# The head of an early-fusion block: order of its loads, and which engine prepares the first text group and the weights' low parts

**Trace summary.** The page is one execution under the profiler, slowest core; times in us unless marked ns, Lnnn a source line. Parts: engine busy times, 40 slices in busy tenths (PEclk is TensorE's granted clock), DMA queues, the critical chain, the costliest instruction groups (busy, mean ns, idle before and its releaser), DMA issues.

```text
span 128.8 us, 2530 instructions
## 1 busy us (share of the span) xinstructions
PE 122.8 (95%) x966; PEld 106.7 (83%) x966; DVE 101.9 (79%) x244; ACT 67.8 (53%) x102; POOL 59.5 (46%) x79
## 2 busy tenths in 40 slices
PE   6989999999999999899999999979999999999991
PEld 6966888888788887689968768858899899999990
DVE  0059989798989799869896995998899959995631
ACT  3000476996999361596137548886654565630000
POOL 1006030018470153167239999998899890200000
DMA  4999991020000300000000000000001100112212
GB/s 136 314 375 402 419 404 66 0 66 18 0 0 0 87 3 5 0 0 5 0 0 0 0 3 5 0 0 3 5 0 41 41 30 16 41 41 81 73 54 81
DMA packets 4620, 9.06 MB, mean 70 GB/s; under 512 B 640, under 2 KB 2688, under 8 KB 4352
## 3 DMA queue, kind: packets, MB, share of 16 engines
q1 hardware_dynamic: 4608, 8.90, 19.5%
HBM read 6.80 MB, written 1.57 MB: 65 GB/s over the span
## 4 chain that ended last, share of the span: by engine, by line
PE 53%; DVE 26%; DMA 6%; POOL 6%; issue 3%; ACT 3%; SPq 2%; DVEq 0%; ACTq 0%; POOLq 0%
PE psum L431 18%; PE psum L437 7%; PE psum L559 7%; PE psum L560 6%; DMA embed<-embed_in 6%; DVE bn_stats L1012 6%; PE psum L588 4%; PE psum L473 3%; POOL bn_rstd L890 3%; DVE up_sign L1028 2%; DVE g_stats L1078 2%; DVE down_sign L1034 2%; PE psum L446 2%; POOL h L897 2%; DVE gT_lo L1092 2%
## 5 line engine op out<-in xcount | busy, mean ns | idle before, releaser
L431 PE MATMUL psum<-down_sign,gT_hi 128*128 128x256 f32 x96 | 23.6, 286 | 0.0
L431 PE MATMUL psum<-down_sign,gT_lo 128*128 128x256 f32 x96 | 23.3, 283 | 0.0
L559 PE MATMUL psum<-up_sign,x2T_hi 128*128 128x512 f32 x48 | 19.8, 413 | 0.1
L772 ACT ACTIVATE gT_hi<-psum,columns 128x512 fp32r<-128x512 f32 x24 | 15.2, 688 | 8.3 <-PE psum L437 8.3
L560 PE MATMUL psum<-up_sign,x2T_low 128*128 128x512 f32 x48 | 18.9, 393 | 0.0
L431 PEld LDWEIGHTS psum<-down_sign,gT_lo 128*128 128x128 f32 x96 | 18.4, 191 | 0.1
L431 PEld LDWEIGHTS psum<-down_sign,gT_hi 128*128 128x128 f32 x96 | 18.3, 191 | 0.1
L1092 DVE SCALAR_TENSOR_TENSOR gT_lo<-psum,columns,gT_hi 128x512 fp32r<-128x512 f32 x24 | 16.8, 740 | 1.4 <-ACT gT_hi L772 1.4
L767 ACT ACTIVATE g<-psum 128x1024 f32<-128x1024 f32 x12 | 12.3, 1026 | 6.4 <-PE psum L560 5.3
L1078 DVE BATCH_NORM_STATS2 g_stats<-g 128x6 f32<-128x512 f32 x24 | 15.2, 675 | 0.0
L740 ACT ACTIVATE act_qkv<-psum,bn_shift,bn_slope 128x512 f32<-128x512 f32 x18 | 12.8, 788 | 4.1 <-DVE bn_shift L1046 4.1
(11 more groups left out here) (99 smaller groups left out, 250.4 us busy)
## 6 DMA issues: line engine op xcount, KB each, us to landing
embed<-embed_in SPq DMA_DIRECT2D x6, 384.0 KB, 6.9
out<-h SPq DMA_DIRECT2D x12, 128.0 KB, 1.7
h<-text_in SPq DMA_DIRECT2D x2, 512.0 KB, 6.5
w_up<-w_up_in SPq DMA_DIRECT2D x1, 1024.0 KB, 9.5
w_down<-w_down_in SPq DMA_DIRECT2D x1, 1024.0 KB, 11.5
w_qkv<-w_qkv_in SPq DMA_DIRECT2D x1, 512.0 KB, 8.3
w_qkv<-w_qkv_in SPq DMA_DIRECT2D x1, 256.0 KB, 7.6
w_proj<-w_proj_in SPq DMA_DIRECT2D x1, 256.0 KB, 11.7
```

Of the source, the lines that this page charges most:

```text
L431: last = pe.matmul(dst, stationary, moving, start=(i == 0), stop=(i == len(pairs) - 1))
L559: pe.matmul(bank, x2T_hi[:, k, at], w, start=(k == 0), stop=False)
L772: act.activation(gT_hi[s % 2][:, c, :], full(("gT", c, order[s])), ACT.Copy, scale=ln_w[:, c:c + 1])\
```

**Starting point.**

| | before |
|---|---|
| median of 3 runs | 130.87 us (130.64 to 131.08) |
| profiled execution, its own time | 130.61 us |
| profiled span | 128.8 us |
| TensorE matmul busy | 122.8 us (95%) |
| VectorE busy | 101.9 us (79%) |
| ScalarE busy | 67.8 us (53%) |
| GpSimd busy | 59.5 us (46%) |
| granted TensorE clock, mean | 1.0 |

**Task.**

```python
h = patches(x) @ W                        # 8 x 64 image tokens, 768 features -> 256
h = concatenate([h, txt], axis=1)         # and 8 x 128 text tokens
xn = layernorm(h)                         # over the 256 features of a token
q, k, v = (sigmoid(4 * (batchnorm(xn @ w.T) - 1)) for w in (Wq, Wk, Wv))
# batchnorm: over all 1,536 tokens, for each of the 256 features
att = (heads(q * k) * 16 ** -0.5) @ (heads(v).T @ heads(v))
h = h + att @ Wp.T + bp
f = layernorm(gelu(layernorm(h) @ ternary(W_fc).T))
h = h + f @ ternary(W_proj).T
```

**Modification.** The third, fourth and fifth embedding chunks are each issued one place earlier among the loads: the third ahead of the first text group, the fourth ahead of the second. TensorE multiplies five chunks before it transposes the first text group, then the sixth chunk, then the first product group of the value projection, and only then transposes the second text group; two product groups now take the matmuls with low parts last. ScalarE normalises the first text group (with a scale and an offset that GpSimd prepares), and converts the second text group before it copies the image tiles. GpSimd, not VectorE, computes the low parts of the value and key weights.

```diff
--- before.py
+++ after.py
@@ -231,6 +231,8 @@
         norm_rstd, _, _ = place("norm_rstd", [P, 2, TILES])
         norm_minus_mean, _, _ = place("norm_minus_mean", [P, TILES])
         norm_offset, _, _ = place("norm_offset", [P, TILES])
+        text_minus_mean, _, _ = place("text_minus_mean", [P, GROUP_TILES])
+        text_offset, _, _ = place("text_offset", [P, GROUP_TILES])
         bn_stats, _, _ = place("bn_stats", [P, 3 * DIM_CHUNKS, GROUPS * 6])
         bn_moments, _, _ = place("bn_moments", [P, 3 * DIM_CHUNKS, 2])
         bn_var, _, _ = place("bn_var", [P, 3 * DIM_CHUNKS])
@@ -303,7 +305,9 @@
         pool_constants = sem("pool_constants")
         norm_stat, norm_moment = sem("norm_stat"), sem("norm_moment")
         norm_var_ready, norm_rstd_ready = sem("norm_var_ready"), sem("norm_rstd_ready")
-        xn_ready, xn2_ready = sem("xn_ready"), [sem(f"xn2_ready_p{pair}") for pair in range(PAIRS)]
+        text_minus_mean_ready, text_offset_ready = sem("text_minus_mean_ready"), sem("text_offset_ready")
+        w_q_lo_ready = sem("w_q_lo_ready")
+        xn_ready, xn2_ready = [sem(f"xn_ready_n{n}") for n in range(GROUPS)], [sem(f"xn2_ready_p{pair}") for pair in range(PAIRS)]
         minus_mean_ready, offset_ready = sem("minus_mean_ready"), sem("offset_ready")
         xT_hi_ready, xT_lo_ready = sem("xT_hi_ready"), sem("xT_lo_ready")
         bn_constants = sem("bn_constants")
@@ -388,12 +392,12 @@
 
             load_embed(0)
             load_embed(1)
+            load_embed(2)
             load_text(0)
-            load_embed(2)
+            load_embed(3)
             load_text(1)
-            load_embed(3)
+            load_embed(4)
             sp.dma_start(squares[:, :], squares_in).then_inc(identity_loaded, 16)
-            load_embed(4)
             load_embed(5)
             sp.dma_start(w_qkv[:, :, 0:DIM], w_qkv_in[:, :, 0:DIM]).then_inc(w_v_loaded, 16)
             sp.dma_start(w_qkv[:, :, DIM:3 * DIM], w_qkv_in[:, :, DIM:3 * DIM]).then_inc(w_kq_loaded, 16)
@@ -442,7 +446,7 @@
                 bank = claim(what)
                 for i, t in enumerate(tiles_of(group)):
                     if k == 0:
-                        pe.wait_ge(xn_ready, GROUP_TILES * order.index(group) + i + 1)
+                        pe.wait_ge(xn_ready[order.index(group)], i + 1)
                     last = pe.transpose(bank[:, P * i:P * (i + 1)], xn[:, t, P * k:P * (k + 1)], identity)
                 last.then_inc(bank_full[BANK[what]], 1)
 
@@ -457,6 +461,24 @@
                         at = 2 * P * k + P * i
                         last = pe.transpose(bank[:, at:at + P], xn[:, t0 + i, P * k:P * (k + 1)], identity)
                 last.then_inc(bank_full[BANK[("x2T", pair)]], 1)
+
+            def qkv_lows_last(m, c, group, n):
+
+                what = ("qkv", m, c, group)
+                bank = claim(what)
+                e = slice(DIM * m + P * c, DIM * m + P * (c + 1))
+                pe.wait_ge(w_qkv_hi_ready, m + 1)
+                for k in range(DIM_CHUNKS):
+                    pe.wait_ge(xT_hi_ready, DIM_CHUNKS * n + k + 1)
+                    pe.matmul(bank, w_qkv_hi[:, k, e], xnT_hi[:, k, cols(group)], start=(k == 0), stop=False)
+                pe.wait_ge(w_qkv_lo_ready, m + 1)
+                for k in range(DIM_CHUNKS):
+                    pe.matmul(bank, w_qkv_lo[:, k, e], xnT_hi[:, k, cols(group)], start=False, stop=False)
+                for k in range(DIM_CHUNKS):
+                    pe.wait_ge(xT_lo_ready, DIM_CHUNKS * n + k + 1)
+                    last = pe.matmul(bank, w_qkv_hi[:, k, e], xnT_lo[:, k, cols(group)], start=False,
+                                     stop=(k == DIM_CHUNKS - 1))
+                last.then_inc(bank_full[BANK[what]], 1)
 
             def qkv(m, c, group, lows_ready=None):
                 what = ("qkv", m, c, group)
@@ -595,19 +617,15 @@
                     transpose_xn(k, group)
 
             first, second, image = order
-            for f in range(4):
+            for f in range(5):
                 embed_chunk(f)
             pe.wait_ge(identity_loaded, 16)
             xnT_group(first)
-            embed_chunk(4)
             embed_chunk(5)
+            qkv_lows_last(V, 0, first, 0)
             xnT_group(second)
-            pe.wait_ge(w_qkv_lo_ready, 1)
-            pe.wait_ge(xT_lo_ready, 2)
-            qkv(V, 0, first)
             qkv(V, 1, first)
-            pe.wait_ge(xT_lo_ready, 4)
-            qkv(V, 0, second)
+            qkv_lows_last(V, 0, second, 1)
             xnT_group(image)
             qkv(V, 1, second)
             qkv(V, 0, image, lows_ready=DIM_CHUNKS * 2)
@@ -627,7 +645,7 @@
 
             value_transpose(0, first)
             value_transpose(0, second)
-            pe.wait_ge(w_qkv_lo_ready, 3)
+            pe.wait_ge(w_q_lo_ready, 1)
             qkv(Q, 0, first)
             qkv(Q, 0, second)
             value_transpose(0, image)
@@ -775,16 +793,21 @@
             first, second, image = order
             act.preload_act_table(ACT.Sigmoid)
 
+            act.wait_ge(text_loaded[0], 16)
+            act.wait_ge(text_offset_ready, 1)
+            for i, t in enumerate(tiles_of(first)):
+                act.activation(xn[:, t, :], h[:, t, :], ACT.Identity, bias=text_offset[:, i:i + 1],
+                               scale=norm_rstd[:, 0, t:t + 1]).then_inc(xn_ready[0], 1)
             act.wait_ge(w_v_loaded, 16)
             w_hi(V)
             for k in range(DIM_CHUNKS):
                 xT_hi(k, first)
+            for k in range(DIM_CHUNKS):
+                xT_hi(k, second)
             for t in range(IMAGE_TILES):
                 bank = full(("embed", t))
                 act.wait_ge(norm_stat, 2 * GROUP_TILES + t + 1)
                 act.activation(h[:, t, :], bank[:, 0:DIM], ACT.Copy).then_inc(embed_ready, 1)
-            for k in range(DIM_CHUNKS):
-                xT_hi(k, second)
             act.wait_ge(w_kq_loaded, 16)
             w_hi(K)
             act.wait_ge(w_up_loaded, 16)
@@ -926,14 +949,31 @@
                     pool.wait_ge(row_term_ready, n + 1)
                     pool.tensor_tensor(h[:, t, :], h[:, t, :], row_term[:, :], ALU.add).then_inc(h2_complete, 1)
 
-            norm_rsqrt(1, 1)
-            norm_rsqrt(2, 2)
-            norm_rsqrt(3, 0)
+            def w_lo(m):
+                e = slice(DIM * m, DIM * (m + 1))
+                pool.wait_ge(w_qkv_hi_ready, m + 1)
+                pool.tensor_tensor(w_qkv_lo[:, :, e], w_qkv[:, :, e], w_qkv_hi[:, :, e].bitcast(fp32), ALU.subtract)\
+                    .then_inc(w_qkv_lo_ready, 1)
+
+            first, second, image = order
+            ts = slice(GROUP_TILES * first, GROUP_TILES * (first + 1))
+            pool.wait_ge(norm_moment, GROUP_TILES)
+            pool.tensor_scalar(text_minus_mean[:, :], norm_moments[:, 0, ts, 0], -1.0, None, ALU.mult)\
+                .then_inc(text_minus_mean_ready, 1)
+            norm_rsqrt(1, first)
+            pool.wait_ge(text_minus_mean_ready, 1)
+            pool.wait_ge(norm_rstd_ready, 1)
+            pool.tensor_tensor(text_offset[:, :], text_minus_mean[:, :], norm_rstd[:, 0, ts], ALU.mult)\
+                .then_inc(text_offset_ready, 1)
+            norm_rsqrt(2, second)
+            w_lo(V)
+            norm_rsqrt(3, image)
+            w_lo(K)
             bn_rsqrt(0)
             bn_rsqrt(1)
             pool.wait_ge(proj_bias_loaded, 16)
-            pool.wait_ge(xn_ready, TILES)
-            first, second, image = order
+            for n in range(GROUPS):
+                pool.wait_ge(xn_ready[n], GROUP_TILES)
             add_bias(range(0, 4))
             bn_rsqrt(qkv_index(K, 0))
             pool.wait_ge(bn_ready, qkv_index(K, 0) + 1)
@@ -984,13 +1024,13 @@
                 dve.wait_ge(norm_rstd_ready, n + 1)
                 for t in tiles_of(group):
                     dve.tensor_scalar(xn[:, t, :], h[:, t, :], norm_moments[:, 0, t, 0:1],
-                                      norm_rstd[:, 0, t:t + 1], ALU.subtract, ALU.mult).then_inc(xn_ready, 1)
+                                      norm_rstd[:, 0, t:t + 1], ALU.subtract, ALU.mult).then_inc(xn_ready[n], 1)
 
             def w_lo(m):
                 e = slice(DIM * m, DIM * (m + 1))
                 dve.wait_ge(w_qkv_hi_ready, m + 1)
                 dve.tensor_tensor(w_qkv_lo[:, :, e], w_qkv[:, :, e], w_qkv_hi[:, :, e].bitcast(fp32), ALU.subtract)\
-                    .then_inc(w_qkv_lo_ready, 1)
+                    .then_inc(w_q_lo_ready, 1)
 
             def xT_lo(n, k, group):
                 dve.wait_ge(xT_hi_ready, n + 1)
@@ -1117,9 +1157,7 @@
             norm_statistics(0, 0, tiles_of(first))
             dve.wait_ge(text_loaded[1], 16)
             norm_statistics(0, GROUP_TILES, tiles_of(second))
-            normalise(0, first)
             normalise(1, second)
-            w_lo(V)
             for k in range(DIM_CHUNKS):
                 xT_lo(k, k, first)
```

(1 more changed line is left out.)

**After the run.** The edit cost 0.74% of the run time.

| | before | after |
|---|---|---|
| median of 11 runs each | 130.89 us (130.64 to 131.29) | 131.97 us (131.16 to 132.32) |
| ratio, with its 95% interval | | 1.0074 (1.0055 to 1.0094) |
| profiled execution, its own time | 130.61 us | 131.16 us |
| profiled span | 128.8 us | 129.4 us |

The kernel is slower by 0.74%.

A forecast was written before the change was run, and what follows sets the result against it. TensorE was taken as the limit in the head. Being 0.6 us later on VectorE and 0.4 us on TensorE was summed to about 0.4 to 0.5 us of loss: 131.3 us, 130.4 to 132.0 in 8 cases of 10.

The forecast's parts named there:

- ScalarE's new order: Head, ScalarE: second text group converted (1.09 us) before the image copies (1.39 us), which end near 20.7 us, not 18.16.
- TensorE's two waits for embedding chunks: Head, TensorE: loading chunks three and four earlier removes both waits, 0.64 us; value products start some 0.6 us earlier.
- a later wait for the image group: Head, TensorE: it arrives near 21.2 us and waits for image tiles whose normalisation ends near 22.1 us.
- the first text group is ready in time: Head: its load lands about 1 us later, but its normalisation is wanted only after five chunks, not four.
- the image group's normalisation was put at 1.37 us: Head, VectorE: image group's normalisation takes 1.37 us and ends near 22.1 us, not 21.25.
- the 0.6 us on VectorE: Sum, VectorE's part: 0.6 us later; the image group's low parts directly follow its conversion, expected at 23.3 us, not 22.69.
- the 0.4 us on TensorE: Sum, TensorE's part: 0.4 us later; the image group's value products follow the conversion and the chain goes on from there.
- The image conversion at 23.3 us: Head, ScalarE: key weights (0.64 us) and absolute values (1.92 us) come first, so conversion starts at 23.3 us, not 22.69.
- VectorE's relief: Head, VectorE: it loses three pieces of work, all before 22 us where other groups decide; counted as nothing.

The follow-up runs named there:

- both edits: Changed kernel, with GpSimd's low parts of value and key weights waiting for the normalisations and ScalarE copying image tiles first: 130.11 us, ratio 0.9965 to the kernel before.

**Why the prediction was right in direction and short in size.**

The prediction was 131.3 us, a loss of 0.33%, within 130.4 to 132.0 us. The kernel took 131.97 us, a loss of 0.74%, just inside the upper end.

**The main cause.** Of the 0.74% that the change costs, 0.44% comes back when one collision is undone: GpSimd's subtraction of the key weights runs while VectorE normalises the image group, and one tile then takes 1.4 us instead of 0.41 us. With that subtraction held back until the group was normalised the kernel took 1.0030 (1.0012 to 1.0047) of the time before, not 1.0074 (1.0055 to 1.0094). These two intervals do not overlap, but they leave the exact share open. With the value weights' subtraction held back alone it took 1.0069 (1.0046 to 1.0092), with both 1.0022 (1.0001 to 1.0044). A second cause, ScalarE's new order, lies behind the first; it is told below. With both undone the kernel took 130.11 us, 0.9965 (0.9949 to 0.9981) of the time before: what is left of the change then gains 0.35%.

**Right in the changed kernel's trace: the waits for loads go, and do not come back as a gain.** The prediction said that TensorE's two waits for embedding chunks, 0.64 us, vanish. They did in that trace; two of the five other traces with the new order of loads still have waits for embedding chunks, 0.3 and 0.5 us in all, so not every execution has the whole gain. It said that a later wait for the image group, on which the chain goes on, takes more than that away, and counted 0.4 us on TensorE. The changed kernel's trace has one wait of TensorE there, 0.9 us, and that one is the slow tile's: with both subtractions held back, no wait was listed, and the group's eight transposes took 1.42 us instead of 1.04, some 0.4 us of small gaps.

**Not quite right: the first text group is ready in time.** The prediction counted nothing for it. With both subtractions held back, the chain started at that group's load and went through ScalarE's normalisation of it, 2.08 us from 11.88 us, before TensorE's transposes. No run gave this group back to VectorE or put the loads back alone, so what it costs is not shown.

**Right: ScalarE's new order costs.** The prediction had the image copies end near 20.7 us instead of 18.16, since the second text group is converted ahead of them, behind transposes that now follow a product group. They ended at 20.5 us. With the collisions taken away, putting the copies first again moved the ratio from 1.0022 to 0.9965 (0.9949 to 0.9981), so the order costs 0.57%. Put first with the collisions in place it gave nothing: 1.0072 (1.0051 to 1.0094). In that trace the subtraction still met the normalisation: it started at 21.24 us, the image group at 21.39 us, and the group took 2.27 us.

**The step that failed: the image group's normalisation was put at 1.37 us.** The prediction took that number from the kernel before, in which GpSimd did nothing at that time, and let it end near 22.1 us. It took 2.34 us and ended at 22.85 us. The prediction counted what VectorE is spared and does not speak of GpSimd's new work, nor of when it runs against VectorE's. With both subtractions held back the kernel stood 0.22% (0.01 to 0.44%) above the kernel before; the prediction's sum, 131.3 over 130.87 us, is 0.33%. So the sum fits a change without the collision, and most of its terms do: in that trace the copies ended at 20.54 us (20.7 was forecast), the normalisation at 21.96 (22.1), and TensorE arrived at 21.36 (21.2). How the 0.6 us on VectorE and the 0.4 us on TensorE make 0.4 to 0.5 us in all, the prediction does not say.

**The image conversion at 23.3 us was right for the wrong reason.** ScalarE was to be busy until then. It was free at 22.87 us and waited 0.4 us for TensorE, which waited for the slow tile. With the key weights' subtraction held back the conversion started at 22.94 us, with both held back at 22.79 us, each time straight behind ScalarE's absolute values. That the prediction named 23.3 us is luck: it had ScalarE busy 0.4 to 0.5 us too long, and the slow tile made up for it.

**Right: VectorE's relief buys nothing here.** Moving the two subtractions alone to GpSimd, in the kernel before, gave 0.9990 (0.9972 to 1.0007). There the image group collided as well, 2.27 us instead of 1.37, but it ended at 22.3 us when TensorE came to it at 22.23 us and took its tiles one by one. So the collision is harmless with some 0.8 us of slack behind it; the new order on ScalarE and TensorE used that slack up.

**The collision, instruction by instruction.** The Trainium skill, "SBUF — State Buffer", section "Who interferes with whom", says that VectorE and GpSimd share a pair of SBUF ports, that a `tensor_scalar` of VectorE can take it when its operands allow a two-port mode, and that whoever issues first holds it for its whole instruction while the other "fully blocks". The changed kernel's trace agrees for the key weights: GpSimd started at 21.07 us, the slow tile at 21.16, and the tile ended at 22.54 us, 0.16 us after the subtraction. Beside the value weights' subtraction the slow tile is drawn as starting 0.01 us ahead of it, so who issued first cannot be read there. That the ports are the reason no run shows; the runs show that the tiles are slow only beside the subtraction. The same section of the Trainium skill says that a VectorE instruction with at most one SBUF input, outside its two-port modes, does not contend. The trace agrees there too: with both subtractions held back, the value weights' one (15.03 to 16.30 us) ran beside two low-part subtractions of VectorE that read one operand from PSUM, and these took 1.29 us together; in the kernel before, with GpSimd idle, they took 1.28 us.

**What stays open.** The profiled execution of the changed kernel lost 0.55 us, the median about 1 us. In that execution the second text group landed at 10.09 us, the earliest of all profiled kernels with the new order of loads (10.09 to 11.23 us; 9.76 us in the kernel before), and the chain hangs on that load. A later landing would then lengthen it, and the times are spread to match: 1.16 us over eleven runs of the changed kernel, 0.32 us over ten of the one with both edits, whose chain does not touch that load. Against it stands the kernel with the value weights' subtraction alone held back: its one trace has no load on the chain either, and its six runs spread over 0.90 us. So that the landing makes the rest of the median's loss is argued, not shown by a run. The order's 0.57% is open in the same way: the medians with both subtractions held back lie 0.97 us apart with the old and the new order of ScalarE (130.11 and 131.08 us), while in the traces the low parts of the image group lie only 0.46 us apart (23.00 and 23.46 us).

**What to carry to other kernels.**

Before work goes to GpSimd, look at what VectorE does in that very stretch: here a two-input subtraction in SBUF, 1.3 us long, held up a VectorE instruction between SBUF operands for 0.9 to 1.0 us. The cost is what the slack behind that instruction does not cover: nothing in the old schedule, 0.44% in the new one. Look for it as one slow instance among equal ones (maximum against median), since it is drawn as busy time and no wait names it. When two causes lie on one chain, undoing one of them alone can show nothing: here the order was worth 0.57%, but only after the collision was gone.

**What the runs showed of the hardware that was not expected.**

The held-up tile was drawn as one busy instruction of 1.29 to 1.43 us instead of 0.41, while GpSimd's subtraction kept its 1.27 to 1.32 us, nearly the same as when it ran apart from the normalisations (1.27 to 1.29 us): in these traces only VectorE pays. ScalarE took 2.08 us for the four tiles that VectorE normalises in 1.38 us.
